# Head normalisation in a fused decoder layer: rates by square root, reciprocal and a spreading product, against rates by logarithm and exponential on all channels

## What was changed

The sums of squares are made by a product with a block of ones for each head (`same_head`), so that each channel gets its head's sum at once, 128x256 for a tile. The eps, which depends on the token and head, is loaded as four rows, high and low parts, rounded by GpSimd and added into the same PSUM bank by a short product (`sums_eps`). ScalarE takes logarithm and exponential (scale -0.5) of each tile in turn with one table that the later softmax uses too, and `spread` and the reciprocal are gone. A ScalarE copy of far scores goes to VectorE in one wider multiplication by the mask. Tile 0's rate, projection and query no longer wait for tile 1; `x` of tile 1 is added by TensorE and its sum copied out by ScalarE. The rounding of half the expert weights, and GpSimd's subtraction for their low part, move behind this stage.

```diff
...
+            pool.wait_ge(s["eps_loaded"], 16)
+            pool.tensor_copy(eps_rows[:, :], eps_loaded[:, :]).then_inc(s["eps_rounded"], 1)
...
-            pool.wait_ge(s["ffn_w_hi"], 2)
-            pool.tensor_tensor(ffn_r[:, 1, :], ffn_w, ffn_r[:, 0, :].bitcast(F32), ALU.subtract).then_inc(s["ffn_w_lo"], 1)
...
                 power(ssq1[:, j:j + 1], rate1[:, j:j + 1], s["sum1_square"], s["rate1"], j + 1)
                 pool.wait_ge(s["rate1"], j + 1)
                 pool.tensor_tensor(diag1[:, j, :], wide_ident[:, :], rate1[:, j:j + 1].broadcast_to([P, P]), ALU.mult).then_inc(s["diag1"], 1)
+
+            pool.wait_ge(s["ffn_w_hi"], 2)
+            pool.tensor_tensor(ffn_r[:, 1, :], ffn_w, ffn_r[:, 0, :].bitcast(F32), ALU.subtract).then_inc(s["ffn_w_lo"], 1)
...
+            act.dma_start(eps_loaded[:, :], a["eps"]).then_inc(s["eps_loaded"], 16)
...
-            act.wait_ge(s["near_scores"], RH)
-            act.activation(probs1[:, 2:4, 0, :], bank[:, 2:4, P:2 * P], ACT.Copy).then_inc(s["far_kept"], 1)
-            act.preload_act_table_set("sqrt_and_others")
+            act.preload_act_table_set("natural_log_exp_and_others")
+
+            def heads_rate(j):
+
+                act.wait_ge(s["square_sums"], j + 1)
+                act.activation(ssq_ln[:, j, :, :], ssq_ps(j), ACT.Ln).then_inc(s["rms_ln"], 1)
+                act.wait_ge(s["rms_ln"], j + 1)
+                act.activation(rms[:, j, :, :], ssq_ln[:, j, :, :], ACT.Exp, scale=-0.5).then_inc(s["rms_rate"], 1)
+
             square(0)
             square(1)
-            act.wait_ge(s["rms_eps"], 1)
-            act.activation(rms_std[:, :, :], ssq[:, :, :], ACT.Sqrt).then_inc(s["rms_root"], 1)
+            heads_rate(0)
+            heads_rate(1)
             act.wait_ge(s["query_w"], 1)
             act.activation(query_w[:, :], query_w_ps, ACT.Copy).then_inc(s["query_w_kept"], 1)
-            act.preload_act_table_set("exp_and_others")
...
             raw_q_out(0)
             sum1_squared(0)
+            act.wait_ge(s["sumT"], 2)
+            act.activation(sumT[:, 1, :], sumT_ps(1), ACT.Copy).then_inc(s["sumT_kept_act"], 1)
+            raw_q32_out(0)
             raw_q_out(1)
             sum1_squared(1)
-            raw_q32_out(0)
             sum1_out(0)
             raw_q32_out(1)
             sum1_out(1)
...
+                dve.memset(same_head[RV * w:RV * w + RV, RV * w:RV * w + RV], 1.0).then_inc(s["block_made"], 1)
...
-            dve.tensor_tensor(probs1[:, 0:2, :, :], bank[:, 0:2, P:3 * P].rearrange("p n (a t) -> p n a t", a=2),
-                              causal[:, :, :].unsqueeze(1).broadcast_to([P, 2, 2, P]), ALU.mult).then_inc(s["decayed"], 1)
-            dve.wait_ge(s["far_kept"], 1)
-            dve.tensor_tensor(probs1[:, 2:4, 1, :], bank[:, 2:4, 2 * P:3 * P], causal[:, 1:2, :].broadcast_to([P, 2, P]), ALU.mult).then_inc(s["decayed"], 1)
-
-            def sums_eps():
-                dve.wait_ge(s["square_sums"], J)
-                dve.tensor_tensor(ssq[:, :, :], bank[:, RATE_BANK[0]:RATE_BANK[1] + 1, 0:RH], rms_eps, ALU.add).then_inc(s["rms_eps"], 1)
+            for n in (0, 2):
+                dve.tensor_tensor(probs1[:, n:n + 2, :, :], bank[:, n:n + 2, P:3 * P].rearrange("p n (a t) -> p n a t", a=2),
+                                  causal[:, :, :].unsqueeze(1).broadcast_to([P, 2, 2, P]), ALU.mult).then_inc(s["decayed"], 1)
 
             def gated(j):
                 dve.wait_ge(s["squares"], j + 1)
                 dve.tensor_tensor(u[:, j, :, :], o_ps(j), gate[:, :, tokens(j)], ALU.mult).then_inc(s["gated"], 1)
 
             def scaled(j):
-                dve.wait_ge(s["spread"], j + 1)
+                dve.wait_ge(s["rms_rate"], j + 1)
                 dve.wait_ge(s["gated"], j + 1)
-                dve.tensor_tensor(og[:, j, :, :], u[:, j, :, :], rate_ps(j), ALU.mult).then_inc(s["scaled"], 1)
+                dve.tensor_tensor(og[:, j, :, :], u[:, j, :, :], rms[:, j, :, :], ALU.mult).then_inc(s["scaled"], 1)
 
             dve.wait_ge(s["value_proj"], 1)
             dve.wait_ge(s["v_zeros"], 1)
                 to = v_bd[rows, :, :]
                 dve.tensor_copy(bass.AP(to.tensor, to.offset + w * XD, [list(to.ap[0]), [2 * STRIP, STRIPS], [STRIP + SLOT, 2], [1, XD]]),
                                 value_ps[rows, :].rearrange("p (g m w c) -> p g m w c", m=2, w=2, c=XD)[:, :, :, w, :]).then_inc(s["value_kept"], 1)
+            gated(0)
             cut = E * D // 2
             dve.wait_ge(s["ffn_loaded"], 16)
             dve.tensor_copy(ffn_r[:, 0, 0:cut], ffn_w[:, 0:cut]).then_inc(s["ffn_w_hi"], 1)
-            gated(0)
+            gated(1)
+            scaled(0)
+            dve.wait_ge(s["sumT"], 1)
+            dve.tensor_tensor(sumT[:, 0, :], sumT_ps(0), xT[:, tokens(0)], ALU.add).then_inc(s["sumT_kept"], 1)
+            scaled(1)
             dve.tensor_copy(ffn_r[:, 0, cut:], ffn_w[:, cut:]).then_inc(s["ffn_w_hi"], 1)
-            sums_eps()
-            gated(1)
-            dve.wait_ge(s["rms_root"], 1)
-            dve.reciprocal(rms[:, :, :], rms_std[:, :, :]).then_inc(s["rms_rate"], 1)
-            scaled(0)
-            scaled(1)
-
-            def x_added(j):
-                dve.wait_ge(s["sumT"], j + 1)
-                dve.tensor_tensor(sumT[:, j, :], sumT_ps(j), xT[:, tokens(j)], ALU.add).then_inc(s["sumT_kept"], 1)
-
-            x_added(0)
-            x_added(1)
...
+            def sums_eps(j):
+                mm(ssq_ps(j), eps_rows[:, J * VD:], eps_rows[:, j * VD:(j + 1) * VD].rearrange("p (n t) -> p n t", n=2), stop=False, skip_group_check=True)
+
             def square_sums(j):
+
                 pe.wait_ge(s["squares"], j + 1)
-                for n in range(2):
-                    last = mm(ssq_ps(j)[:, 2 * n:2 * n + 2], squares[:, j, n, :], sel[:, :], skip_group_check=True)
-                last.then_inc(s["square_sums"], 1)
-
-            def spread(j):
-
-                pe.wait_ge(s["rms_rate"], 1)
-                for n in range(RH):
-                    w = n % 2
-                    last = mm(rate_ps(j)[RV * w:RV * w + RV, n // 2, :], rms[:, j, n:n + 1].broadcast_to([P, RV]), ident[:, :],
-                              tile_position=(0, RV * w), skip_group_check=True)
-                last.then_inc(s["spread"], 1)
+                mm(ssq_ps(j), same_head[:, :], squares[:, j, :, :], start=False, skip_group_check=True).then_inc(s["square_sums"], 1)
...
-            pe.wait_ge(s["centre_made"], 1)
-            pe.wait_ge(s["gate"], 1)
-            mm(query_w_ps, centre, w_xq, skip_group_check=True).then_inc(s["query_w"], 1)
-            pe.wait_ge(s["sel_made"], 2)
+            pe.wait_ge(s["eps_rounded"], 1)
+            pe.wait_ge(s["block_made"], 2)
+            sums_eps(0)
+            sums_eps(1)
             square_sums(0)
             square_sums(1)
 
+
+            pe.wait_ge(s["centre_made"], 1)
+            mm(query_w_ps, centre, w_xq, skip_group_check=True).then_inc(s["query_w"], 1)
+            pe.wait_ge(s["gate"], 1)
+            mm(sumT_ps(1), ident[:, :], xT[:, tokens(1)], stop=False, skip_group_check=True)
+
             def sums_T(j):
 
                 pe.wait_ge(s["scaled"], j + 1)
                 for n in range(2):
-                    last = mm(sumT_ps(j), ret_w[:, n, :], og[:, j, n, :], start=n == 0, stop=n == 1, skip_group_check=True)
+                    last = mm(sumT_ps(j), ret_w[:, n, :], og[:, j, n, :], start=j == 0 and n == 0, stop=n == 1, skip_group_check=True)
                 last.then_inc(s["sumT"], 1)
 
             def raw_query(j):
                 for m in range(2):
                     mm(bank[:, MAX_BANK[j] + m, :], raw_q[:, j, :], key_bd[:, 8 * m:8 * m + 8, :].rearrange("p n k -> p (n k)")).then_inc(s["x_scores"], 1)
 
-            spread(0)
-            spread(1)
 
             pe.wait_ge(s["ret_w_scaled"], 1)
             pe.wait_ge(s["value_kept"], 2)
             sums_T(0)
             pe.wait_ge(s["query_w_kept"], 1)
-            sums_T(1)
             pe.wait_ge(s["sumT_kept"], 1)
             raw_query(0)
             token_sums(0)
-            pe.wait_ge(s["sumT_kept"], 2)
-            raw_query(1)
+            sums_T(1)
             pe.wait_ge(s["key_masked"], 1)
             x_scores(0)
+            pe.wait_ge(s["sumT_kept_act"], 1)
+            raw_query(1)
             token_sums(1)
             x_scores(1)
...
-    c["rms_eps"] = (EPS * RV * RK * np.exp(-2 * log_decay * at)).astype(np.float32)
+
+    eps = (EPS * RV * RK * np.exp(-2 * log_decay[:, None] * np.arange(T))).astype(np.float32)
+    eps_hi = (eps.view(np.uint32) & np.uint32(0xFFFFE000)).view(np.float32)
+    split = np.stack([eps_hi, eps - eps_hi]).reshape(2, 2, 2, J, P).transpose(0, 2, 3, 1, 4).reshape(4, J * VD)
+    c["eps"] = np.concatenate([split, np.arange(P)[None, :] // RV == np.arange(4)[:, None] % 2], axis=1).astype(np.float32)
```

(38 more changed lines are left out.)

## The computation

```python
B, T, H, dk, dv = 8, 256, 4, 32, 64                      # model width 128
q, k = _apply_rotary(x @ Wq.T, x @ Wk.T)                 # by heads
v = (x @ Wv.T)
scores = einsum('bhtd,bhsd->bhts', q * dk ** -0.5, k) * decay_mask
o = einsum('bhts,bhsd->bhtd', scores, v)
rms = rsqrt(mean(o * o, axis=-1, keepdims=True) + EPS)   # one rate for each token and head
o_g = o * rms * g_norm_w * silu(x @ Wg.T)
x = _layernorm(x + o_g @ Wo.T)
x = _layernorm(x + cross_attention(x, ctx))              # 16 heads of 8, 64 keys
x = _layernorm(x + mixture_of_experts(x))                # top 2 of 8 experts
```

## Where the time went without the edit

| | |
|---|---|
| time, median of 3 runs | 44.05 us (43.66 to 44.24) |
| profiled execution, its own time | 43.36 us |
| its span, slowest core (core 5) | 41.5 us; all cores 40.2 to 41.5 us |
| busy on core 5 | PE 33.9 us (82%), PEld 26.8 (65%), DVE 26.2 (63%), ACT 18.1 (44%), POOL 13.5 (32%) |
| chain that ended last on core 5 | PE 59%, DVE 20%, issue 6%, ACT 4%, POOL 3% |
| mean granted clock | core 0 1.000, core 5 0.931 |

### One profiled run, no edit

How to read it: one execution, slowest core, us unless ns; L and a number is a source line. 1 busy time by engine, 2 the same in 40 slices (tenths; PEclk the granted TensorE clock), 3 DMA queues, 4 the chain that set the end, 5 groups by cost and what they waited for, 6 DMA issues and landing times.

```text
span 41.5 us, 958 instructions; the slowest of 8 cores (40.2 to 41.5 us)
## 1 busy us (share of the span) xinstructions
PE 33.9 (82%) x342; PEld 26.8 (65%) x342; DVE 26.2 (63%) x101; ACT 18.1 (44%) x44; POOL 13.5 (32%) x27
## 2 busy tenths in 40 slices
PE   0999999999999389999898997986799999791000
PEld 0777556488778369997586995772598799670000
DVE  1884468673986661316995059987678899628700
ACT  0840100857990780055829199100528996040000
POOL 3920000094994990007920000028000095003600
PEclk9999999999999985559999999999999999999855
DMA  0179889830000000000000000000000000000021
GB/s 0 16 132 288 228 249 297 292 96 5 0 0 16 0 0 0 0 0 0 0 8 0 0 16 0 0 0 0 0 0 0 0 0 0 16 0 0 0 81 46
DMA packets 1444, 1.85 MB, mean 45 GB/s; under 512 B 416, under 2 KB 928, under 8 KB 1440
## 3 DMA queue, kind: packets, MB, share of 16 engines
q1 hardware_dynamic: 1296, 1.72, 14.8%
q10 hardware_dynamic: 144, 0.08, 1.2%
HBM read 1.66 MB, written 0.13 MB: 43 GB/s over the span
## 4 chain that ended last, share of the span: by engine, by line
PE 59%; DVE 20%; issue 6%; ACT 4%; POOL 3%; POOLq 1%
PE bank L674 57%; DVE inv_sb L555 5%; POOL ln_rate L282 3%; ACT h_sb L407 3%; DVE ln_stats L564 3%; DVE acc L649 2%; DVE neg_max L535 2%; PE bank L698 2%; ACT diag L424 2%; POOLq L71 1%; DVE ln_mv L570 1%; DVE og L504 1%; DVE u L499 1%; DVE x L580 1%; DVE y L580 1%
## 5 line engine op out<-in xcount | busy, mean ns | idle before, releaser
L282 POOL TENSOR_TENSOR ln_rate<-ln_var,minus_half 128x1 f32<-128x1 f32 x4 | 2.2, 547 | 10.1 <-DVE ln_var L575 10.0
L674 PE MATMUL bank<-warm 128*128 128x256 bf16 x16 | 3.6, 419 | 1.0 <-DVE warm L435 1.0
L674 PE MATMUL bank<-ffn_r,x_r 128*128 128x512 f32 (+1 forms) x18 | 3.7, 353 | 0.0
L674 PEld LDWEIGHTS bank<-warm 128*128 128x128 bf16 x16 | 2.2, 146 | 1.9 <-DVE warm L435 1.0
L535 DVE TENSOR_REDUCE neg_max<-bank 128x8 f32<-128x512 f32 x4 | 2.6, 684 | 1.2 <-PE bank L674 1.2
L674 PEld LDWEIGHTS bank<-ffn_r,x_r 128*128 128x128 f32 x18 | 2.8, 189 | 0.5
L287 POOL TENSOR_TENSOR v_decayed_sb<-v,small_pack 128x256 f32<-128x256 f32 x2 | 1.2, 612 | 5.8 <-ACT v L332 5.8
L555 DVE RECIPROCAL inv_sb<-bank 128x64 f32<-128x64 f32 (+1 forms) x3 | 2.0, 683 | 1.6 <-PE bank L674 1.6
L318 POOL TENSOR_TENSOR diag<-ident,w_all 128x128 f32<-128x128 f32 x4 | 1.5, 411 | 4.3 <-DVE w_all L637 4.3
L407 ACT ACTIVATE h_sb<-bank 128x512 f32<-128x512 f32 x4 | 2.4, 593 | 0.9 <-PE bank L674 0.8
L392 ACT ACTIVATE probsT<-bank 128x512 f32<-128x512 f32 (+1 forms) x3 | 2.1, 737 | 1.5 <-PE bank L674 1.5
(11 more groups left out here) (142 smaller groups left out, 85.7 us busy)
## 6 DMA issues: line engine op xcount, KB each, us to landing
ffn_pack<-ffn_dram SPq DMA_DIRECT2D x1, 580.0 KB, 7.8
mid_pack<-mid_dram SPq DMA_DIRECT2D x1, 320.0 KB, 5.8
first_pack<-first_dram SPq DMA_DIRECT2D x1, 256.0 KB, 3.7
second_pack<-second_dram SPq DMA_DIRECT2D x1, 256.0 KB, 4.7
late_pack<-late_dram SPq DMA_DIRECT2D x1, 128.0 KB, 5.6
out_dram<-y SPq DMA_DIRECT2D x2, 64.0 KB, 1.6
small_pack<-small_dram ACTq DMA_DIRECT2D x1, 76.5 KB, 3.9
bias_r<-bias_hi SPq DMA_DIRECT2D x1, 4.0 KB, 5.6
```

The source lines that it names most:

```text
L282: pool.tensor_tensor(rate, var_eps, minus_half[:, 0:var_eps.shape[-1]], ALU.pow).then_inc(done, 1)
L674: return pe.matmul(o, l, r, start=start, stop=stop, **k)
```

## On the chip

Faster: a run takes 1.4% less time than it did.

| | kernel before | changed kernel |
|---|---|---|
| median of 5 runs | 43.88 us | 42.97 us |
| lowest to highest | 43.54 to 44.24 us | 42.65 to 44.73 us |
| ratio, with its 95% interval | | 0.9863 (0.9817 to 0.9909) |
| instructions on the profiled core | 958 | 925 |

What follows compares the result with a forecast made beforehand. The prediction took a serial chain through four engines, none full, to set the time: 1.1 us from earlier scaling plus perhaps 0.1 from projecting tile 1 later, so 44.05 - 1.2 = 42.85 us; predicted 42.8 us, range 42.1 to 43.6.

Steps and rivals of the forecast that it cites:

- 1.2 us of a shorter chain: Serial chain from tile 1's squares through four engines to scaling: cut, with tile 0 going alone, taking 44.05 to 42.85 us.
- Scaling of tile 0 starts 1.1 us sooner: Chain from tile 0's squares: product near 12.8 us taking 0.60, logarithm and exponential about 0.75, scaling near 14.2 instead of 15.3.
- Tile 1 behind tile 0's query gives 0.1 us more: Projection stage: projecting tile 1 behind tile 0's query gives perhaps 0.1 us more gain.
- Tile 1's lateness is hidden under tile 0's maxima, and nothing further down gives the gain back: Cross attention's maxima: tile 1's rate comes 0.75 us after tile 0's, hidden by tile 0's maxima (1.29 us for two).
- The clock falls no more, since TensorE idles less: TensorE before the first maximum: core 5 lost 1.09 us to a half clock; the new order idles less, no more expected.
- The added work stays off the path: Beside the path: small load and rounding on GpSimd, wider VectorE mask (about 0.3 us, covered by head products), later expert-weight low part.

## Looking back

### Why the time came out in range and the gain only half as large

The kernel has one stretch in question: after the retention heads, tile by tile, come rates, scaling, projection, query, scores and maxima of two tiles of 128 tokens. VectorE finds the maxima and is the common tail of both tiles.

**The main cause of the measured outcome.** On a core whose TensorE keeps its full clock the change gains nothing by the end: the first exponential of the cross attention starts 12.14 us behind the first masked scores (VectorE's first `ret_probs`, ahead of this stretch, from which each core's trace is counted) before and after, and the last instruction 31.8 to 32.0 us before and 31.8 to 31.9 us after. What made the kernel faster by 1.4% (0.60 us) is that the kernel before has, in this stretch, falls of TensorE's granted clock from 2.4 to 1.2 GHz, each of 1.10 to 1.18 us for its core: two of 16 cores in two traced executions, and each was the slowest of its eight. The changed kernel had none in 16 traced cores. The mean clocks of the executions that were not traced say the same: cores with a fall have 0.926 to 0.959 in the traces and all others 0.964 or more, and by this mark 36 of 168 cores of the kernel before fell, in 17 of 21 executions, each time with the slowest core among them, and none of 72 of the changed kernel. The cores that fell took 41.5 us in the mean; the others took 40.4 us before the change and 40.5 us after it.

**That the time lay in the range is luck.** The term that carried the forecast, 1.2 us of a shorter chain, came to nothing at the end; a term that had no place in the sum, the falls of the clock, gave the 0.60 us; and the range was wide enough to hold it.

**That the falls come from what TensorE leaves undone there** is shown by three kernels. Seven unused products in the two gaps of the old kernel, with its chain untouched, left no fall in 16 traced cores nor, by the mark above, in 96 cores of 12 executions, and made it faster in one of two sets, 0.9890 (0.9825 to 0.9956), and by no clear amount in the other, 0.9949 (0.9887 to 1.001); the change itself measured 0.9869 (0.9797 to 0.9942) on the same chip. The first gap made 1.37 us long instead of 0.73 gave falls on six of eight cores; the same gap filled, none of eight. The Trainium skill, page "TensorE: Matmul & The Clock Gate", section "Part 1: The HAM clock gate (the "warmup" mystery)", says that a monitor sets the gate by how busy TensorE has been recently; by that rule a busier stage keeps its clock, and six of eight against none of eight agrees. The changed kernel, which by recorded busy time is no busier than the old one here and yet kept its clock, shows that recorded busy time alone does not tell which kernel falls.

**The prediction, point by point.**

- *Scaling of tile 0 starts 1.1 us sooner.* Right mechanism, size off: 0.72 us. In the time scale of the old core 0 the product over the squares began at 12.98 us instead of 12.8, because two eps products (12.38 to 12.81 us in its own trace) stood ahead of it, and the head products before them ended 0.07 us later than in the old kernel; it took 0.73 us to be seen by ScalarE instead of 0.60, and logarithm and exponential with their hops 0.87 instead of 0.75. These three make 0.43 us; less rounding, they are the difference.
- *Tile 1 behind tile 0's query gives 0.1 us more.* Wrong in sign. The lead shrank from 0.72 to 0.66 us at tile 0's maxima.
- *Tile 1's lateness is hidden under tile 0's maxima, and nothing further down gives the gain back.* This is the step that failed. Tile 1's maxima start at 10.86 us behind the first masked scores in both kernels. Tile 0's query is scaled on VectorE ahead of them, and it waits 0.63 us for a product that spreads tile 0's rate; in TensorE's queue that product stands behind tile 1's scores, which now come 1.4 us after tile 0's scores (18.49 against 17.05 us). The prediction looked at when tile 1's data would be ready and not at what stood in line behind them. With this one product moved ahead of the scores the kernel took 42.41 us, ratio 0.9726 (0.9633 to 0.9819), and tile 1's maxima and the end came about 0.6 us earlier on every core. With the old order of both tiles put back and the new rates kept, tile 1's maxima came 0.64 us earlier too.
- *The clock falls no more, since TensorE idles less.* The first half held, and it turned out to be the whole measured gain; yet the prediction counted the chain's 1.2 us in its sum and gave this no term. The reason given was false: TensorE's busy time on core 0 leaves 0.91 us idle from 13 to 17 us before (1.27 of 2.00 us busy from 13 to 15 us, 1.82 from 15 to 17) and 1.08 us after (all of 13 to 14, then 0.40, 0.66 and 0.86 us busy). Two things differ. The longest single gap is 0.73 us before and 0.60 us after. And the work ahead of it is of another kind: in the old kernel one us of it was eight recorded products of two columns each, in the new one products of 256 and of 128 columns. Which of the two keeps the clock was not tried.
- *The added work stays off the path.* Right but for the first 0.18 us above: the eps products, and 0.07 us in the products ahead of them.

**How large the share of the clock is** shows in the spans. The longest span of an execution is 41.43 us in the mean for the old kernel, 40.95 us with the fill and 40.93 us with the change; among the cores of the old kernel that kept their clock the longest is 40.85 us. So 0.5 us goes with the falls, and no trace and no span shows a gain of the change beyond them. The fill's two ratios are 0.2 and 0.5 us and the change's 0.6 us; the intervals overlap, and the difference lies outside the spans, where the filled kernel has 2.2 to 2.3 us and the others 2.0 us.

### What to carry to other kernels

When one of two interleaved tiles is made faster, follow the slower tile to the engine that serves both, and read every queue there: an in-order product that belongs to the fast tile but stands behind the slow tile's data gives the whole lead back. Align traces by an instruction ahead of the change before comparing them; here that showed 0.00 us of gain on a full-clock core where the times said 0.6. With eight cores, look at each core's granted clock in the changed stage, and at each core's mean clock and span in every execution, before a small gain is put down to the shorter chain: two traces alone made the falls look like one core in eight, and 21 executions had 36 in 168.

### What the runs showed of the hardware that was not expected

- In the old kernel TensorE stands for 0.73 us behind eight recorded products of two columns, and for 0.18 us later on. All cores have these gaps; one of eight fell in each traced execution (core 5, then core 0), the second of them before the gap of 0.18 us came. On core 5 the clock was at half from about 15.2 to 18.7 us, with TensorE busy for nearly all of it.
- Seven bfloat16 128x256 products in such gaps cost the chain nothing that can be seen: scaling and first maximum stayed at 6.31 and 9.39 us behind the first masked scores on all 16 cores.
- Cores at full clock repeat to 0.02 us in this stretch, so that one trace shows what five pairs of times cannot.
